# Newton steps and one key sum moved to VectorE, last head's weighted sum split over two PSUM banks, last output in two transfers

## The diff under test

Three parts. In the ramp, the three Newton steps for batches 2 and 3 run on VectorE, fused to three instructions each, right behind the guess, and no longer as four instructions each on GpSimd; and VectorE takes the sum of the rotation of slot 0's key (`rotate(0, 1)`, at s = -3) that GpSimd made. In the last slot, the weighted sum of tokens 0 to 255 stands in `u_bank` and that of tokens 256 to 511 in `s_bank[0]`; copy, subtraction and the waits of the output products go by these halves. The output of batch 3 leaves in two transfers of two token tiles each.

```diff
--- before.py
+++ after.py
@@ -175,7 +175,7 @@
         st_out = sem("st_out")
 
         stats, var_ok, std_ok = sem("stats"), sem("var_ok"), sem("std_ok")
-        inv_step, guess_ok, newton_ok, pool_step = sem("inv_step"), sem("guess_ok"), sem("newton_ok"), sem("pool_step")
+        inv_step = sem("inv_step")
         xn_ok, xt_ok, xhi_ok, xlo_ok = sem("xn_ok"), sem("xt_ok"), sem("xhi_ok"), sem("xlo_ok")
         wd_hi_ok, wd_lo_ok = sem("wd_hi_ok"), sem("wd_lo_ok")
         ct_ok, cthi_ok, ctlo_ok = sem("ct_ok"), sem("cthi_ok"), sem("ctlo_ok")
@@ -297,9 +297,19 @@
 
             return s in SCATTERS
 
+        def sums_keys(s):
+
+            return moves_rows(s) or s in (-3,)
+
         def late(m):
 
             return m > F_LAST + 1
+
+        def u_parts_of(m):
+
+            if m < SLOTS - 1:
+                return ((0, T, u_bank, 4 * m + 4),)
+            return (0, T // 2, u_bank, 4 * m + 2), (T // 2, T, s_bank[0], 4 * m + 4)
 
         def turn_bank(m, j):
             return f_bank if late(m) and j % 2 else pt_bank
@@ -457,12 +467,18 @@
                 if f >= STILES - 1:
                     weights_in(f + 1 - STILES, 0)
                     weights_in(f + 1 - STILES, 1)
-            for b in (0, 2, 1, 3):
+            for b in (0, 2, 1):
                 sp.wait_ge(add_ok, NT * (SLOTS - 8 + 2 * b + 2))
                 sp.wait_ge(yadd_ok, groups_added(b))
                 sp.dma_start(out_d[b].rearrange("(i p) d -> p i d", p=P),
                              acc[:, NT * b:NT * b + NT, :]).then_inc(st_out, 16)
-            sp.wait_ge(st_out, 16 * B)
+
+            for h in range(2):
+                sp.wait_ge(add_ok, NT * SLOTS - 2 + 2 * h)
+                sp.wait_ge(yadd_ok, groups_added(3))
+                sp.dma_start(out_d[3][T // 2 * h:T // 2 * (h + 1)].rearrange("(i p) d -> p i d", p=P),
+                             acc[:, 3 * NT + 2 * h:3 * NT + 2 * h + 2, :]).then_inc(st_out, 16)
+            sp.wait_ge(st_out, 16 * (B + 1))
 
 
         @block.tensor
@@ -590,9 +606,13 @@
                     pe.wait_ge(clo_ok, B)
                 pe.wait_ge(ptlo_ok, 4 * m + j + 1)
                 _, b, _ = where(m)
-                t, a, n = NT * b + j, PT_AT[j], T - j * P
-                last = product(u_bank[:, j * P:T], [((c_hi[:, t, :], c_lo[:, t, :]),
-                                                     (pt_hi[:, a:a + n], pt_lo[:, a:a + n]))], j == 0, j == NT - 1)
+                t, at = NT * b + j, PT_AT[j] - j * P
+                for a, z, bank, done in u_parts_of(m):
+                    first = max(a, j * P)
+                    if first < z:
+                        last = product(bank[:, first - a:z - a], [((c_hi[:, t, :], c_lo[:, t, :]),
+                                                                   (pt_hi[:, at + first:at + z], pt_lo[:, at + first:at + z]))],
+                                       j == 0, 4 * m + j + 1 == done)
                 last.then_inc(w_ok, 1)
 
             def head_output(m, h):
@@ -600,8 +620,9 @@
                 if not exists(m):
                     return
                 par, b, hp = where(m)
+                if h == 0 or m == SLOTS - 1:
+                    pe.wait_ge(ulo_ok, m + 1 + h)
                 if h == 0:
-                    pe.wait_ge(ulo_ok, m + 1)
                     pe.wait_ge(m_lo_ok, m // 8 + 1)
                     if m % 8 == 3 and m // 8 + 1 < PAIRS:
                         pe.wait_ge(m_lo_ok, m // 8 + 2)
@@ -870,8 +891,9 @@
                 if not exists(m):
                     return
                 need(ac, d_ok, 2 * m)
-                ac.wait_ge(w_ok, 4 * (m + 1))
-                ac.activation(u_hi[:, :], u_bank[:, :], ACT.Copy).then_inc(uhi_ok, 1)
+                for a, z, bank, done in u_parts_of(m):
+                    ac.wait_ge(w_ok, done)
+                    ac.activation(u_hi[:, a:z], bank[:, 0:z - a], ACT.Copy).then_inc(uhi_ok, 1)
 
             def sorted_parts(f):
                 t = routed(f)
@@ -998,29 +1020,10 @@
             weights_low(0)
             pool.wait_ge(ld_table, 16 * N_TABLE)
 
-            steps = {"pool": 0}
-
-            def step(ins):
-
-                steps["pool"] += 1
-                ins.then_inc(pool_step, 1)
-                pool.wait_ge(pool_step, steps["pool"])
-
             def shared_parts():
                 for n, c in enumerate(PART):
                     pool.wait_ge(sh_hi_ok, n + 1)
                     pool.tensor_tensor(wt[:, 1, c], raw_f[:, c], f32(wt[:, 0, c]), ALU.subtract).then_inc(sh_lo_ok, 1)
-
-            def inverse_std():
-
-                v, r, m = (rstd[:, k, 2 * NT:TT] for k in range(3))
-                pool.wait_ge(guess_ok, 1)
-                for n in range(3):
-                    step(pool.tensor_tensor(m, r, r, ALU.mult))
-                    step(pool.tensor_tensor(m, m, v, ALU.mult))
-                    step(pool.tensor_scalar(m, m, -0.5, 1.5, ALU.mult, ALU.add))
-                    pool.tensor_tensor(v if n == 2 else r, m, r, ALU.mult).then_inc(newton_ok, 1)
-                    pool.wait_ge(newton_ok, n + 1)
 
             def expert_parts(n):
                 pool.wait_ge(part_hi_ok, n + 1)
@@ -1124,14 +1127,13 @@
                 if moves_rows(s):
                     for n in scatter_steps(s)[:2]:
                         scatter(n)
-                else:
+                if not sums_keys(s):
                     rotate(s + 3, 1)
                 rot_parts(s + 3, 0)
                 rot_parts(s + 3, 1)
                 sin_product(s + 4, 0)
                 if s == -LEAD:
                     shared_parts()
-                    inverse_std()
                 for n in part_steps(s):
                     if n in BY_POOL:
                         expert_parts(n)
@@ -1195,10 +1197,12 @@
             def guess_std():
 
                 t = slice(2 * NT, TT)
-                v, r = (rstd[:, k, t] for k in range(2))
+                v, r, m = (rstd[:, k, t] for k in range(3))
                 ve.wait_ge(inv_step, B)
                 step(ve.tensor_scalar(v, mv[:, t, 1], EPS, None, ALU.add))
-                ve.tensor_scalar(r.bitcast(I32), v.bitcast(I32), -0.5, 1597463007.0, ALU.mult, ALU.add).then_inc(guess_ok, 1)
+                step(ve.tensor_scalar(r.bitcast(I32), v.bitcast(I32), -0.5, 1597463007.0, ALU.mult, ALU.add))
+                for n in range(3):
+                    newton(v, r, m, v if n == 2 else r)
 
             def normalised(b):
                 for t in range(NT * b, NT * b + NT):
@@ -1381,8 +1385,9 @@
                     return
                 if m == 0:
                     ve.wait_ge(st_zero, 16 * 3)
-                ve.wait_ge(uhi_ok, m + 1)
-                ve.tensor_tensor(u_lo[:, :], u_bank[:, :], f32(u_hi[:, :]), ALU.subtract).then_inc(ulo_ok, 1)
+                for n, (a, z, bank, _) in enumerate(u_parts_of(m)):
+                    ve.wait_ge(uhi_ok, m + 1 + n)
+                    ve.tensor_tensor(u_lo[:, a:z], bank[:, 0:z - a], f32(u_hi[:, a:z]), ALU.subtract).then_inc(ulo_ok, 1)
 
             def add_head(m, h):
 
@@ -1503,10 +1508,9 @@
                 gate_h(f)
                 gate_up(f)
                 if s == 1 - LEAD:
-                    ve.wait_ge(newton_ok, 3)
                     normalised(2)
                 row_max(s + 2, 2)
-                if moves_rows(s):
+                if sums_keys(s):
                     rotate(s + 3, 1)
                 pt_parts(s + 1, 0)
                 if s > -LEAD:
```

## The program it belongs to

```python
x = L0_attn_x                                  # 4 batches x 512 tokens x 256
xn = layernorm(x)
# attention, 16 heads of 128, causal, keys and values from a latent of 128
q = (xn @ wq).reshape(B, T, H, Dh)
c_kv = xn @ w_down
k, v = split((c_kv @ w_up).reshape(B, T, H, 2 * Dh))
q, k = apply_rope(q), apply_rope(k)
attn = softmax(where(causal, einsum('bqhd,bkhd->bhqk', q, k) * scale, -inf))
out = einsum('bhqk,bkhd->bqhd', attn, v).reshape(B, T, H * Dh) @ wo
# eight experts of 176 hidden units, the best two by sigmoid gate, and one shared expert
y = (silu(xn @ w1[e]) * (xn @ w3[e])) @ w2[e]  # weighted by the gate, over 2 experts per token
shared = silu(xn @ sw1) * (xn @ sw3) @ sw2
return x + out + y + shared
```

## The kernel as it stood

| | |
|---|---|
| time, median of three (lowest to highest) | 727.55 us (727.2 to 729.07) |
| profiled execution: its time, its span | 727.86 us, 724.6 us |
| busy share of the span: TensorE, VectorE, ScalarE, GpSimd | 96%, 87%, 83%, 76% |
| mean granted TensorE clock | 0.995 of full speed |
| TensorE idle before the transposes of batch 2 (31.42 us), released by VectorE's `c_lo` of batch 1 | 4.59 us |
| normalisation of the four tiles of batch 2 (27.68 us), of batch 3 (35.88 us) | 2.42 us, 1.38 us |
| GpSimd's sine product of slot 0's key | 27.72 us, 1.26 us |
| last three output products end, last addition ends | 720.3 us, 721.3 us |

### One profiled run, no edit

How to read it: one execution, slowest core, us unless ns; L and a number is a source line. 1 busy time by engine, 2 the same in 40 slices (tenths; PEclk the granted TensorE clock), 3 DMA queues, 4 the chain that set the end, 5 groups by cost and what they waited for, 6 DMA issues and landing times.

```text
span 724.6 us, 15679 instructions
## 1 busy us (share of the span) xinstructions
PE 693.2 (96%) x4530; PEld 624.3 (86%) x4530; DVE 629.8 (87%) x1754; ACT 604.2 (83%) x1512; POOL 550.1 (76%) x511
## 2 busy tenths in 40 slices
PE   5598989999999999999999999999999999999996
PEld 4487878888888999999999999999999999998885
DVE  6677999999998889889888988988898898889985
ACT  4467687888888899899989889988998999889983
POOL 3654576878875779888888788888798788888891
PEclk9899999999999999999999999999999999999999
DMA  9553523434335465656457555655656564522103
GB/s 292 185 178 99 170 72 117 163 127 128 116 125 164 123 163 128 196 140 164 118 142 208 132 151 137 185 150 134 163 129 195 141 166 116 133 43 66 60 1 116
DMA packets 65556, 100.28 MB, mean 138 GB/s; under 512 B 9697, under 2 KB 38977, under 8 KB 65473
## 3 DMA queue, kind: packets, MB, share of 16 engines
q1 hardware_dynamic: 58032, 89.70, 40.1%
q0 software_dynamic: 7152, 9.34, 7.8%
q10 hardware_dynamic: 288, 0.26, 0.1%
HBM read 70.50 MB, written 28.78 MB: 137 GB/s over the span
## 4 chain that ended last, share of the span: by engine, by line
PE 83%; DVE 8%; ACT 4%; issue 3%; POOL 1%; DMA 0%; DVEq 0%; ACTq 0%; POOLq 0%
PE qk_proj L474 16%; PE u_acc L474 15%; PE scores L474 15%; PE out_acc L474 12%; PE ffn L474 10%; PE probs_t L580 8%; PE ffn L661 2%; ACT swapped L836 1%; PE ffn L635 1%; DVE rot L1346 1%; DVE acc L1401 1%; PE out_acc L481 1%; DVE bn L1171 1%; ACT split L828 1%; PE ffn L683 1%
## 5 line engine op out<-in xcount | busy, mean ns | idle before, releaser
L1038 POOL TENSOR_TENSOR swapped<-swapped,sin_t 128x512 f32<-128x512 f32 x128 | 167.8, 1311 | 113.6 <-DVE rot L1353 82.4
L1053 POOL TENSOR_TENSOR qk_lo<-rot,qk_hi 128x512 fp32r<-128x512 f32 x128 | 164.6, 1296 | 9.9 <-ACT qk_hi L845 8.0
L1377 DVE TENSOR_TENSOR pt_lo<-probs_t,pt_hi 128x512 fp32r<-128x512 f32 x238 | 117.6, 494 | 47.5 <-ACT pt_hi L867 47.0
L836 ACT ACTIVATE swapped<-qk_proj 64x512 f32<-64x512 f32 x256 | 152.0, 594 | 8.2 <-PE qk_proj L474 3.6
L856 ACT ACTIVATE probs<-scores,nbias 128x512 f32<-128x512 f32 (+3 forms) x256 | 134.8, 527 | 22.4 <-DVE nbias L1362 19.9
L867 ACT ACTIVATE pt_hi<-probs_t 128x512 fp32r<-128x512 f32 x238 | 105.0, 441 | 30.4 <-PE probs_t L580 18.3
L1362 DVE CUSTOM_DVE_ANT_0 scores<-scores,mask 128x512 f32<-128x512 f32 (+3 forms) x256 | 125.4, 490 | 4.4 <-PE scores L474 2.2
L1401 DVE SCALAR_TENSOR_TENSOR acc<-out_acc,rsum,acc 128x256 f32<-128x256 f32 x256 | 111.2, 476 | 6.2 <-PE out_acc L474 4.2
L580 PE MATMUL probs_t<-ident,probs 128*128 128x128 f32 x604 | 105.5, 273 | 3.2 <-DVE pt_lo L1377 3.0
L1346 DVE TENSOR_TENSOR rot<-qk_proj,cos_t 128x512 f32<-128x512 f32 x128 | 87.5, 684 | 11.4 <-ACT swapped L836 10.7
L474 PE MATMUL scores<-qk_hi 128*128 128x512 f32 (+3 forms) x256 | 93.6, 365 | 1.4 <-ACT probs L856 1.1
(11 more groups left out here) (191 smaller groups left out, 1920.9 us busy)
## 6 DMA issues: line engine op xcount, KB each, us to landing
wt<-expert_parts SPq DMA_DIRECT2D x39, 704.0 KB, 4.5
wt<-expert_parts SPq DMA_DIRECT2D x39, 512.0 KB
raw_a<-in_attn SPq DMA_DIRECT2D x8, 768.0 KB, 5.2
xs_sorted<-u_lo SPq DMA_DIRECT2D x3, 1677.0 KB, 7.9
xs<-xs_sorted SPq DMA_DIRECT2D x39, 129.0 KB, 2.5
expert_parts<-split SPq DMA_DIRECT2D x8, 352.0 KB, 2.4
expert_parts<-raw_f SPq DMA_DIRECT2D x8, 352.0 KB, 2.3
ys_tokens<-mask SPq DMA_DIRECT2D x1, 2176.0 KB, 9.4
```

Of the source, the lines that this page charges most:

```text
L836: last = ac.activation(swapped[64 * half:64 * half + 64, which, :], qk_bank[64 - 64 * half:128 - 64 * half, :], ACT.Copy)
L1038: pool.tensor_tensor(swapped[:, which, :], swapped[:, which, :], sin_t[:, :], ALU.mult).then_inc(sinm_ok[which], 1)
L1053: pool.tensor_tensor(qk_lo[:, m % 2, which, :], rot[:, which, :], f32(qk_hi[:, m % 2, which, :]), ALU.subtract).then_inc(rlo_ok[which], 1)
L1377: ve.tensor_tensor(pt_lo[:, c], turn_bank(m, j)[:, 0:n], f32(pt_hi[:, c]), ALU.subtract).then_inc(ptlo_ok, 1)
```

## Measured

Run time went down by 0.65%.

The changed kernel takes 723.19 us (722.32 to 723.64) against 727.84 us (727.2 to 729.07) for the kernel before, measured beside it: 4.65 us less, a ratio of 0.9935 with a 95% interval of 0.9924 to 0.9945. That is faster by 0.65%, inside the predicted range (722.8 to 726.5 us) but near its lower edge, and the gain is 1.6 times the 2.95 us of the prediction's sum.

What follows compares the result with a forecast made beforehand. The prediction took a chain of waits, not a full engine, to bound the kernel where the change acts. Ramp 1.1, last head 1.15 and last transfer 0.7 sum to 2.95 us off 727.55 us: 724.6 us, range 722.8 to 726.5 us.

Steps and rivals of the forecast that it cites:

- The Newton steps cost VectorE 1.8 us instead of 3.7 us on GpSimd: Ramp, batch 2's inverse deviation: twelve GpSimd steps become nine on VectorE; normalisation starts only about 0.6 us sooner.
- GpSimd's sine product now runs earlier: Ramp, normalisation: four tiles took 2.44 us beside this product, 1.38 us undisturbed; up to 1 us more comes off.
- The key's sum on VectorE delays the latents' low parts: Ramp: the sum goes from 1.28 us on GpSimd to 0.6 us on VectorE, delaying TensorE's transposes; ramp net 1.1 us off.
- Nothing behind the ramp waits for a transfer: After the ramp: no later work waits for a transfer, so the ramp's 1.1 us should last.
- 1.15 us off the last head's output: End: 0.61 us copy and 0.70 us subtraction by halves; first pair hides under products, about 0.85 us of second left.
- 0.7 us off the last transfer: End: last transfer carries 256 KB instead of 512 KB; such stores land in 2.0 and 3.0 us, 0.7 us taken.
- The rival: Ramp: earlier sine product delays VectorE's first guess 1.3 us, TensorE idles into a lower clock; 729.9 us, chance of slower 0.04.

## Afterwards

### Why the prediction was right in its direction and short in its sum

The kernel became faster by 4.65 us, 727.84 to 723.19 us, where 2.95 us were forecast. The gain came from the ramp (the software pipeline's first steps) and from the end, in about equal parts. The main cause, the largest single term, is the earlier end of the ramp, as forecast but larger: batch 2's normalisation starts 0.85 us and ends 1.25 us earlier, the key's sum behind it is 0.6 us shorter on VectorE than it was on GpSimd, and ScalarE's expert split, which waits behind that sum, begins 2.0 us earlier (30.03 instead of 32.02 us). Of that 1.67 us are left at slot 62 in the profiled execution. The other part is the end: 0.93 us from the last head in halves, 0.68 us from the smaller last transfer, and about 0.9 us that lies outside the profiled span and that the forecast did not have. With the ramp's part of the change alone the kernel took 725.29 us against 727.98 us, with the end's part alone 725.13 us against 727.98 us; 2.7 and 2.85 us off. They add to 5.5 us, and, measured beside them, the whole change, with three unused semaphores declared, took 5.5 us off (722.47 us). By the forecast it would have been 1.1 and 1.85 us.

- *The Newton steps cost VectorE 1.8 us instead of 3.7 us on GpSimd, and normalisation starts 0.6 us sooner, since the rotation and cosine product now come behind them.* Right, and the start was a little earlier than that: nine steps from 23.82 to 25.60 us, then 1.3 us of the other two, and a start 0.85 us sooner (26.83 instead of 27.68 us).
- *GpSimd's sine product now runs earlier, out of the way of the normalisation, which gives up to 1 us more.* Wrong in its second half. The product for the key waits for the rotation of the query, which moved behind the Newton steps, so it started at 26.45 us, 1.27 us sooner than before (27.72 us), but again lay beside the normalisation. The four tiles took 2.03 us instead of 2.42 us and not 1.38 us. Only the first of them was long, 1.06 us instead of 1.45 us, against 0.40 us for each of the others, and both times it ended about 0.15 us behind the sine product (27.89 and 27.73 us; before the change 29.13 and 28.98 us). So the normalisation ended 1.25 us sooner because the sine product did, and its own earlier start was absorbed. The wait stands in the code of the sine product; it had been overlooked.
- *The key's sum on VectorE delays the latents' low parts, which TensorE's transposes wait for, so the net of the ramp is 1.1 us.* This is the step that failed: the shorter sum was counted as a cost and was a gain. The transposes were indeed delayed by it, and that cost nothing, because TensorE had its key projection after them, and that waited at least as long: for the next cosine product, behind ScalarE's swap, behind the expert split, behind the key's high part, behind the key's sum. With the sum back on GpSimd the transposes started 0.66 us sooner and the split and the projection 0.69 us later, and the kernel took 724.09 us, against 722.47 us for the whole change measured beside it; the single executions of the two overlap, so it is the trace and not the time that shows it. So the Newton steps brought 1.3 us to the split (32.02 to 30.72 us) and the sum 0.7 us (30.72 to 30.03 us), and the term was 2.0 us in the trace and 2.7 us in time with the ramp's part alone. That the forecast came as near as it did is in part luck: its two terms (0.6 and up to 1 us) had the normalisation end up to 1.6 us sooner, which was too much, and then took the sum off instead of adding it. The sum's gain is also used up: with it on VectorE the last transpose ends at 32.74 us, level with the cosine product, and the projection follows at 32.89 us.
- *Nothing behind the ramp waits for a transfer, so its gain should last.* Partly wrong: the lead, measured at VectorE's reciprocal in each of the 64 slots, fell from 2.23 us at slot 0 to 1.67 us at slot 62. Over the seven profiled kernels with the whole new ramp it was 1.57 to 3.13 us at slot 0 and 1.18 to 2.67 us at slot 62. Of that 0.2 us went at slot 4 and 0.3 us between slots 14 and 16, and so it did in every kernel with the whole new ramp. With the key's sum back on GpSimd 0.4 us went at slot 5 and nothing at slot 16; with the old ramp nothing went at either. What took it was not traced.
- *1.15 us off the last head's output.* It was 0.93 us, from 7.95 to 7.02 us between the last reciprocal and the last addition; the kernel with the last sum whole again had 7.98 us. The wait between TensorE's last weighted product and its first output product fell by 1.1 us, from 1.46 us (717.16 to 718.62) to 0.35 us (715.66 to 716.01), as forecast. But the weighted products themselves, six more and narrower ones, took 2.29 us (713.37 to 715.66) instead of 2.11 us (715.05 to 717.16), and this 0.18 us was not in the sum. The wait that is left belongs to the first half, not the second: its products ended at 714.62 us, but its signal stands behind the second half's products of the same key tile, at 715.02 us, and the copy began at 715.12 us.
- *0.7 us off the last transfer.* Right: the span ended 2.6 us and not 3.3 us after the last addition, and with the two transfers made one again it was 3.4 us.
- *What the sum did not have:* 1.2 us of the profiled pair, about 0.9 us typically, lies outside the span, where no row could price it. The kernel before had 2.2 to 3.5 us between its span and its time, in the middle 3.0 us; the changed one 2.1 us every time. Neither idle semaphores, nor the ramp, nor one last transfer changed that. It came back when the last head's weighted sum was made whole (2.4 to 3.0 us), and went again with one bank but halved products, and with one bank but halved copies. Its mechanism stays open.
- *The rival, that GpSimd's earlier sine product holds up VectorE's guess, TensorE idles into a lower clock and the kernel ends slower.* The clock part did happen, though not by way of the guess: the guess's first step took 1.13 us (1.11 us before), since the sine product came only after it, and TensorE waited for the cosine product that now came behind the Newton steps. TensorE waited 3.28 us before the query projection at 27.06 us (1.33 us before the change) and ran it at a granted clock of 0.50, 1.2 GHz, where it had run it at 1.00. It was too small to turn the outcome: the low stretch came earlier and also ended earlier (in the stretch 35 to 37 us the clock was 0.85, before the change 0.50), and two executions of the same ramp differed by 0.63 us through it. The Trainium skill (TensorE: Matmul & The Clock Gate, What's actually happening) says that the array runs at either 1.2 or 2.4 GHz by how busy it has been; by that rule a longer wait ahead of the projection costs speed in it, and the trace agrees: 0.63 us for most of its products instead of 0.39 us.

### What to carry to other kernels

When work moves from one engine to another, follow every order of instructions that meets at the place, and price the gain at the wait that ends last behind it: here the visibly idle TensorE waited for two chains, and the one that ended last went through ScalarE. Work that filled a wait comes behind what replaces the wait, and so does all that waits for it, on other engines too. At the end of a kernel, a last result in halves and a last transfer of half the size were each worth 0.7 to 0.9 us here, and the time outside the span should be compared as well as the span.

### What the runs showed of the hardware

- Time outside the span of two kinds: 2.01 to 2.18 us in all executions of seven kernels, the changed one among them, and 2.19 to 3.46 us, changing from one execution to the next, in three others, the kernel before among them. What the seven have and the three lack is at least one more matmul, or one more copy and subtraction, for the last head; how that acts is open.
- A tiny VectorE instruction can take over 1 us beside GpSimd. The guess's first step, on 128x8 elements, took 1.13 us while GpSimd's subtraction of 704 columns in two pieces ran, and the next one, right behind it, 0.17 us. The timeline of the changed kernel:

```profile
20.61 2.94 POOL L1026 TENSOR_TENSOR wt<-raw_f,wt 128x704 fp32r<-128x704 f32 x2 [2.82 <-ACT wt L843]
...
22.45 1.13 DVE L1202 TENSOR_SCALAR rstd<-mv 128x8 f32<-128x8 f32 x1
...
23.61 0.17 DVE L1203 TENSOR_SCALAR rstd<-rstd 128x8 int32<-128x8 int32 x1
```

  It ended at 23.58 us, just as the GpSimd instructions did (23.55 us). In all ten profiled kernels it ended within 0.04 us of them, also where it started later and took only 0.80 or 0.93 us. In the same way the first normalisation tile ended 0.14 to 0.16 us behind GpSimd's sine product in all ten. So the instruction was held until GpSimd's ended, and not slowed by a factor. It also went the other way: before the change, GpSimd's first Newton step took 0.58 us and the eleven others 0.20 us, and it ended at 24.52 us, just behind a 128x512 sum on VectorE (24.46 us). The Trainium skill (GPSIMD Engine Reference, Specifications) lists GpSimd's SBUF interfaces as shared with VectorE, with contention for VectorE instructions in a two-port mode or with two SBUF inputs; that these two kinds of VectorE instruction are held agrees with it, but no run here changed their form.
- Executions of one and the same ramp differed in slot 0's reciprocal by up to 1.6 us (53.20 to 54.76 us), part of it by when TensorE's clock rose.
